# A graph layer's second attention: its softmax, norms and residual sum laid out as a chain over two tiles

## The diff under test

- **x and the biases.** The eviction of the projection adds `b1` (x) in place of the row `proj_b`, and now waits for the load of x. `proj_b` and `lno_b` come in through PE: each of the ten PSUM banks begins with two matmuls of one row (`ones_row` times a row of `rows`). The separate additions of x (L1145) and `xagain_used` go. SP's first pieces of the shared expert wait for the last eviction (`mm_used` 50) instead.
- **The chain.** `dense(1)` on DVE becomes `second()`. The reciprocals of all five tiles are taken at once. For tile c, one operation gives the minimum part straight from PSUM; the maximum part becomes a Relu on ACT, also from PSUM; their sum becomes one operation with the -1 in it. The norm's second row operation takes `x2` in place of `lno_b`, so that L1207 goes. Between the minimum of tile c and the sum of tile c stands the norm and the residual sum of tile c - 1; after the statistics of tile c stands the last norm of tile c - 1. `transposed_lo(3, c - 3)` stands one tile later than before.
- **ACT's order** follows: four copies of probabilities first, then for each tile Relu, Exp, (in the first tile the fifth copy), `transposed_hi(3, c - 3)`, the square root of x2's tile c - 1, that of gnn's tile c. PE waits for the Relu (`elu_max`) where it waited for the minimum.

`dense(0)`, the first attention, only loses its branches for l = 1.

```diff
@@ SP
-            sp.wait_ge(xagain_used, 1)
+            sp.wait_ge(mm_used, 50)
             for q in range(6):
...
@@ ACT, dense(l)
                 if l == 1:
                     for u in range(T):
                         exps(u)
+                    for v in range(PT_SLOTS):
+                        copy_probs(v)
+                    for c in range(T + 1):
+                        if c < T:
+                            act.wait_ge(elu_min[l], c + 1)
+                            pv = ps[0:P, 4 + 2 * (c % 2):6 + 2 * (c % 2), 0:HALF]
+                            act.activation(elu_o2[:, :].rearrange("p (a d) -> p a d", a=2), pv, ACT.Relu,
+                                           scale=rden[:, c, 0:1]).then_inc(elu_max[l], 1)
+                            act.activation(elu_m2[:, :], elu_m2[:, :], ACT.Exp).then_inc(elu_exp[l], 1)
+                        if c == 0:
+                            copy_probs(PT_SLOTS)
+                        if c >= 3:
+                            transposed_hi(3, c - 3)
+                        if c >= 1:
+                            ln_sqrt(3, c - 1)
+                        if c < T:
+                            ln_sqrt(2, c)
+                    return
...
@@ DVE, project(i)
-                    products_out(8 + q, x2, 3, "proj", tiles=(t,))
+                    dve.wait_ge(xagain_loaded, 16 * len(PARTS))
+                    u = 5 * (8 + q) + t
+                    dve.wait_ge(mm_full, u + 1)
+                    dve.tensor_tensor(x2[:, t, q * HALF:(q + 1) * HALF], ps[0:P, u % 4, 0:HALF],
+                                      b1[:, t, q * HALF:(q + 1) * HALF], ALU.add).then_inc(mm_used, 1)
...
@@ DVE, in place of finish(c) and the l == 1 branches of dense
+            def second():
+                dve.wait_ge(mm_used, 50)
+                dve.memset(at[:, :, :, N:TP].bitcast(F32), 0.0)
+                dve.wait_ge(probs_ready[1], T)
+                after(dve.tensor_scalar(rden[:, :, 0:1], den[:, :, 0:1], 1e-30, None, ALU.max))
+                after(dve.reciprocal(rden[:, :, 0:1], rden[:, :, 0:1]))
+                for c in range(T + 1):
+                    if c < T:
+                        dve.wait_ge(agg_full[1], c + 1)
+                        pv = ps[0:P, 4 + 2 * (c % 2):6 + 2 * (c % 2), 0:HALF]
+                        dve.tensor_scalar(elu_m2[:, :].rearrange("p (a d) -> p a d", a=2), pv, rden[:, c, 0:1], 0.0,
+                                          ALU.mult, ALU.min).then_inc(elu_min[1], 1)
+                    if c >= 1:
+                        o = gnn[:, c - 1, :]
+                        ln_rstd(2, c - 1)
+                        after(dve.scalar_tensor_tensor(out=o, in0=o, scalar=mv[:, c - 1, 0:1], in1=rows[0:P, 0, :],
+                                                       op0=ALU.subtract, op1=ALU.mult))
+                        after(dve.scalar_tensor_tensor(out=x2[:, c - 1, :], in0=o, scalar=rstd[:, c - 1:c], in1=x2[:, c - 1, :],
+                                                       op0=ALU.mult, op1=ALU.add))
+                        ln_stats(c - 1, x2[:, c - 1, :])
+                    if c >= 3:
+                        transposed_lo(3, c - 3)
+                    if c < T:
+                        dve.wait_ge(elu_exp[1], c + 1)
+                        dve.wait_ge(elu_max[1], c + 1)
+                        dve.scalar_tensor_tensor(out=gnn[:, c, :], in0=elu_m2[:, :], scalar=-1.0, in1=elu_o2[:, :],
+                                                 op0=ALU.add, op1=ALU.add).then_inc(out_ready[1], 1)
+                        dve.wait_ge(out_ready[1], c + 1)
+                        ln_stats(c, gnn[:, c, :])
+                    if c >= 1:
+                        ln_rstd(3, c - 1)
+                        normalise(c - 1, x2[:, c - 1, :], xf[:, c - 1, :]).then_inc(ln_done, 1)
...
@@ PE, products(q, n)
+                    if q >= 8:
+                        for r in (3, 1):
+                            pe.matmul(ps[0:P, u % 4, 0:HALF], ones_row[:, :], rows[0:1, r, (q - 8) * HALF:(q - 7) * HALF],
+                                      start=r == 3, stop=False)
...
@@ PE, dense(l)
-                            pe.wait_ge(elu_min[l], c - 1)
+                            pe.wait_ge((elu_min, elu_max)[l][l], c - 1)
```

More of the change, by code:

```diff
@@ L723, in exps, with copy_probs @@
                     act.activation(o, i, ACT.Exp, bias=mxv[:, c, h:h + 1]).then_inc(exp_ready[l], 1)
+                def copy_probs(v):
+                    act.wait_ge(pt_full[l], v + 1)
+                    if v >= PT_SLOTS:
+                        act.wait_ge(agg_full[l], v - PT_SLOTS + 1)
+                    m = v % PT_SLOTS
+                    act.copy(pt[:, m * N:(m + 1) * N], pt_psum(v)).then_inc(pt_copied[l], 1)
                 if l == 1:
@@ L730, in dense @@
+                    return
+                for u in range(H * T + OUT_LAG + 2):
+                    if u < H * T:
                         exps(u)
-                    v = u - COPY_LAG[l]
+                    v = u - COPY_LAG
                     if 0 <= v < H * T:
[L733 to L737, removed]
@@ L738, in dense @@
-                    if l == 0 and v == H * T - 1:
+                        copy_probs(v)
+                    if v == H * T - 1:
                         weights_hi([4])
                         transposed_hi(1, 0)
-                    c, rest = divmod(u - ELU_LAG[l] + 1, H)
+                    c, rest = divmod(u - ELU_LAG + 1, H)
                     if rest == 0 and 1 <= c <= T:
-                        elu_m = (elu_m_t, elu_m2)[l][:, :]
                         act.wait_ge(elu_min[l], c)
[L745 to L751, removed]
+                        act.activation(elu_m_t[:, :], elu_m_t[:, :], ACT.Exp).then_inc(elu_exp[l], 1)
+                        if c == T:
@@ L1129, in dense @@
                         probs(u)
-                for u in range(H * T + OUT_LAG[l] + (2 if l == 0 else 0)):
-                    if l == 0 and u < H * T:
+                    second()
+                    return
+                for u in range(H * T + OUT_LAG + 2):
+                    if u < H * T:
                         c, h = divmod(u, H)
@@ L1139, in dense @@
                             joined(c + 1)
[L1140 to L1149, removed]
+                    c, rest = divmod(u - NORM_LAG + 1, H)
+                    if rest == 0 and c == T:
                         weights_lo([4])
@@ L1157, in dense @@
                         pv = ps[0:P, 4 + 2 * (c % 2):6 + 2 * (c % 2), 0:HALF]
[L1158 to L1165, removed]
+                        for b in range(2):
+                            last = dve.tensor_tensor(
+                                elu_o[:, b * HALF:(b + 1) * HALF].rearrange("p (h d) -> p h d", d=DH),
+                                pv[:, b, :].rearrange("p (h d) -> p h d", d=DH),
+                                rden[:, c, 4 * b:4 * b + 4].unsqueeze(2).to_broadcast([P, 4, DH]), ALU.mult)
                         after(last)
                         dve.tensor_scalar(elu_m, elu_o, 0.0, None, ALU.min).then_inc(elu_min[l], 1)
[L1169 to L1175, removed]
+                        dve.scalar_tensor_tensor(out=elu_o, in0=elu_o, scalar=0.0, in1=b1[:, c, :],
+                                                 op0=ALU.max, op1=ALU.add).then_inc(elu_max[l], 1)
+                    c, rest = divmod(u - OUT_LAG + 1, H)
                     if rest == 0 and 1 <= c <= T:
@@ L1214, in _ @@
             dve.wait_ge(counts_ready, 1)
-            dense(0, b1)
+            dense(0)
             for t in range(2, T):
@@ L1617, in _ @@
             pe.wait_ge(gw_lo, 1)
-            pe.wait_ge(elu_min[1], 4)
+            pe.wait_ge(elu_max[1], 4)
             for t in range(3):
```

50 lines of the change are left out of this document (16 added, 34 removed).

## The computation

```
xn  = layernorm(x)
x   = x + gnn(xn) + mix(xn)          # two branches side by side
x   = x + ffn(layernorm(x))          # routed experts and a shared one
gnn(xn):  h   = layernorm(gatv2(xn; 8 heads) + xn) * ln1_w + ln1_b
          out = gatv2(h; 1 head)
          return layernorm(out) * lno_w + lno_b
gatv2:    logits per edge (10625 edges) -> softmax over the edges of a node
          out = elu(sum over edges of alpha * fs[src])
mix:      linear attention; its last step is out @ proj_w.T + proj_b
```

## Where the time went without the edit

| | us |
|---|---|
| median of 3 runs | 1425.2 (1421.56 to 1425.47) |
| the profiled execution, its own time | 1419.24 |
| its span in the trace | 1417.4 |

### Profiler output for the unedited kernel

How to read it: one execution, slowest core, us unless ns; L and a number is a source line. 1 busy time by engine, 2 the same in 40 slices (tenths; PEclk the granted TensorE clock), 3 DMA queues, 4 the chain that set the end, 5 groups by cost and what they waited for, 6 DMA issues and landing times.

```text
span 1417.4 us, 15860 instructions
## 1 busy us (share of the span) xinstructions
PE 1029.6 (73%) x5499; PEld 859.4 (61%) x5499; DVE 943.6 (67%) x1678; ACT 564.3 (40%) x735; POOL 611.8 (43%) x581
## 2 busy tenths in 40 slices
PE   5956455556551677798999999618267998999982
PEld 5954333333330676797778787507245997888871
DVE  6539777777774787543544354475488655999993
ACT  3304333333331788310443434410033323777770
POOL 0026777777773000003777777787400000333330
PEclk9987877866676788899999999858687799999995
DMA  9855666666666641146777766858412126999986
GB/s 337 343 182 167 198 197 196 200 195 198 195 201 162 169 101 60 46 125 218 233 228 222 219 193 192 257 167 243 124 67 66 56 101 238 394 403 406 404 328 178
DMA packets 85033, 290.85 MB, mean 205 GB/s; under 512 B 15970, under 2 KB 37768, under 8 KB 84341
## 3 DMA queue, kind: packets, MB, share of 16 engines
q0 software_dynamic: 34656, 145.11, 33.7%
q1 hardware_dynamic: 46822, 130.71, 27.3%
q10 hardware_dynamic: 3488, 14.16, 2.5%
HBM read 258.31 MB, written 31.62 MB: 205 GB/s over the span
## 4 chain that ended last, share of the span: by engine, by line
POOL 33%; PE 29%; issue 12%; DVE 11%; DMA 9%; ACT 5%; SPq 1%; DVEq 0%; POOLq 0%; ACTq 0%
POOL dense_logits L582 12%; POOL ring_s L571 11%; POOL ring_d L577 9%; PE ps L1435 9%; PE ps L1436 9%; PE ps L1437 9%; DMA ring_d<-table_dst,dst_i 4%; ACT de L723 2%; DVE ring_s L997 1%; DVE stats L887 1%; DMA y_in<-y_rows 1%; DMA dl_b<-dense_logits 1%; DMA dl_a<-dense_logits 1%; PE ps L1526 1%; DVE tree L1098 1%
## 5 line engine op out<-in xcount | busy, mean ns | idle before, releaser
L997 DVE TENSOR_TENSOR ring_s<-ring_s,ring_d 128x776 f32<-128x776 f32 (+1 forms) x168 | 162.0, 964 | 256.9 <-DMA ring_d<-table_dst,dst_i 256.9
L571 POOL DMA_INDIRECT ring_s<-table_src,src_i x168 | 171.2, 1019 | 364.1 <-DVE fd_stage L926 301.6
L1491 PE MATMUL ps<-hot_s,hot_d 128*125 128x512 f16 (+1 forms) x840 | 181.4, 381 | 163.0 <-DVE hot_s L1004 162.8
L1491 PEld LDWEIGHTS ps<-hot_s,hot_d 128*125 128x125 f16 x840 | 114.2, 176 | 230.4 <-DVE hot_s L1004 173.2
L582 POOL DMA_INDIRECT dense_logits<-logits,cell_i x168 | 206.2, 1227 | 51.4 <-issue 50.9
L577 POOL DMA_INDIRECT ring_d<-table_dst,dst_i x168 | 163.9, 976 | 51.2 <-issue 51.2
L697 ACT ACTIVATE hot_d<-iota_h,dst_bias 128x626 f16<-128x626 f16 x84 | 68.6, 816 | 221.7 <-PE ps L1491 221.6
L1435 PE MATMUL ps<-wp,at 128*125 128x384 f32 x300 | 105.5, 352 | 10.9 <-DVE at L910 4.1
L609 POOL COPY gather_i<-lst 128x1 int32 (+1 forms) x16 | 7.4, 462 | 244.0 <-DVE lst L1355 149.0
L1436 PE MATMUL ps<-wp,at 128*125 128x384 f32 x300 | 104.1, 347 | 0.0
L1437 PE MATMUL ps<-wp,at 128*125 128x384 f32 x300 | 103.7, 346 | 0.0
(11 more groups left out here) (248 smaller groups left out, 2333.7 us busy)
## 6 DMA issues: line engine op xcount, KB each, us to landing
eraw<-in_moe_w_dram SPq DMA_DIRECT2D x50, 768.0 KB, 6.6
raw<-in_moe_w_dram SPq DMA_DIRECT2D x44, 768.0 KB, 7.3
dense_logits<-neg ACTq DMA_DIRECT2D x1, 12288.0 KB, 41.1
mix_w<-in_qkv_wT_dram SPq DMA_DIRECT2D x18, 384.0 KB, 6.3
dl_a<-dense_logits SPq DMA_DIRECT2D x2, 2187.5 KB
dl_b<-dense_logits SPq DMA_DIRECT2D x2, 2187.5 KB
y_in<-y_rows SPq DMA_DIRECT2D x5, 672.0 KB
ring_s<-table_src,src_i POOLq DMA_INDIRECT x168, 4.2
```

The costliest lines, as they stand in the source:

```text
L571: pool.indirect_dma_start(out=ring_s[:, j, 0:WL[l]], out_offset=None, in_=table_src[l], in_offset=bass.IndirectOffsetOnAxis(ap=src_i[:, t: ...
L997: dve.tensor_tensor(ring_s[:, j, 0:WL[l]], ring_s[:, j, 0:WL[l]], ring_d[:, j, 0:WL[l]], ALU.add).then_inc(z_ready[l], 1)
L1491: last = pe.matmul(ps[0:P, b, o:o + s1 - s0], hot_d[:, j, c * P:(c + 1) * P], hot_s[:, j, s0:s1], start=start and (n <= 5 or n == 9), stop ...
```

## Measured

Faster: a run takes 0.53% less time than it did.

The changed kernel took 1414.99 us (median of 7 runs, 1413.3 to 1418.6) against 1425.47 (7 runs, 1420.39 to 1431.34) for the kernel before. The ratio on record is 0.9947, with a 95% interval of 0.9922 to 0.9973 (the quotient of the two medians, 0.9926, lies inside it). Two later comparisons of the same kernel gave 0.996 (0.994 to 0.998) and 0.9973 (0.9951 to 0.9994). By the means it is faster by 10.4, 4.5 and 3.0 us, about 5 when the three are weighted by their errors. Three executions that took 1833, 1895 and 5305 us are left out of all means, ratios and errors here.

What follows compares the result with a forecast made beforehand. No one engine was taken to bound the whole: POOL 33%, PE 29%, DVE 11% of the chain. Tile 3 ready 4.0 us earlier plus 2.67 us of waits gone made 6.7, so 1425.2 - 6.7 = 1418.5 us; range 1413 to 1424.5.

Steps and rivals of the forecast that it cites:

- The additions of x are hidden: Ahead of the first aggregate on DVE: removing five additions, about 1.0 us each, gives nothing; uncovered it would give 5.0.
- The wait for x lies in a hole: First of ten evictions in the edge loop: DVE at most some 0.3 us late, POOL about 1 us in hand; taken as 0.
- The slower case for x: Rival in the edge loop: x landing after about 982.8 stalls DVE, then POOL, and lengthens the loop; chance 0.07.
- The rows on PE: Edge loop: 20 one-row matmuls, 6.6 to 13 us in all from above, hidden under PE's 29.32 us idle; taken as 0.
- A: Stage measured in the experiments: PE's first matmul of the projection to DVE's last eviction; 48.2 us before, 51.6 changed.
- The pieces behind the logits: SP's queue: first shared-expert pieces behind the dense logits' loads, taken as 0; rival up to 5.9 us late, chance 0.05.
- The chain: DVE's tiles after the first aggregate: 12.08 us a tile becomes 7.74, or 9.05 with low part and its wait.
- X: Moment when tile 3's normalised tile is ready: 1086.74 before, forecast 1082.75, 4.0 us earlier; shared expert 21.8 us behind it.
- B: Stage from DVE's first operation on the first aggregate to the shared expert's first matmul; 70.8 us before, 62.2 changed.
- The clock: Rival: PE's clock falls before transposes and fourth aggregate, 2.3 us more; gain 4.4, time 1420.8; chance 0.25.
- ACT as the bound: Rival in the chain: a table switch costs twice 1.30 us, 5.8 in all; gain 0.9, time 1424.3; chance 0.06.
- The shift is not passed on: Rival: DVE's splits, ACT's casts or pieces end later than the gate; gain 2 to 4, time about 1422; chance 0.12.

Runs made afterwards that it cites:

- the chain alone: Kernel before with only the chain over two tiles; additions of x and SP's wait kept, no one-row matmuls, lno_b left out: ratio 0.9953 (0.9932 to 0.9975).
- the eviction alone: Kernel before with only one-row matmuls, x in the eviction, no separate additions, SP's wait on the last eviction: ratio 1.0048 (1.0026 to 1.0069).

## Looking back

### Why the prediction was right, point by point

The direction, the forecast of 1418.5 within 3.5 us, and the range held. The mechanism of the chain was right; but two errors of opposite sign lie under the number, so that it came so close is in part luck.

- *The additions of x are hidden.* Right: the chain alone kept them and was as fast.
- *The wait for x lies in a hole.* Right: 0.61 us, and in the other profiles none to 2.4. The slower case for x did not occur.
- *The rows on PE: "I take 0".* **This step failed.** Its size was wrong by counting: the 20 records of an aggregate are ten matmuls in f32, each in two records, so 20 more matmuls are 40 records, 15.5 us at 0.39, and not 6.6 to 13. Its cover was wrong as well. PE's idle 29 us come after the last product; what had to be compared was PE's time for a bank with the gathers' pace, 4.22 us. A bank without rows was below it, 3.2 us (18 records of products, 0.175 us from start to start, in the run without rows); 4.84 is above. The dose shows it: with no, one, two and four matmuls of a row, A was 47 to 51 (over 50 only where DVE adds the biases), 48.2, 51 to 53 and 80.5 us. One of the prediction's own signs, POOL's last scatter not later than before, failed by it (1017.91 against 1011.44; 3.6 us of this are A's later start). The price is 3.4 to 4.8 us of stage A. In the time it is less certain: 0.7 to 2.8 us by the four runs with fewer or no rows beside the same chain, 6.2 by the eviction alone.
- *The pieces behind the logits: 0.* Nearly: 0.3 us.
- *The chain.* Right in its mechanism, and its gain was put a little small: 40.9 us to X against 42.35, since several steps took less from start to start than they were priced at (the minimum 0.93 where the sum has 1.05, the statistics 1.18 for 1.27, the sum of both halves 0.95 for 1.05), and 21.3 against 21.8 behind it. B gave 8.7 us where the sum had 6.7. That PE and not the splits sets the gate's end was right. One reading was loose: the 8.11 us in the earlier trace rows are put down to ACT's copy there; that copy stood behind a square root, which had waited for DVE. The sum does not hang on it.
- *The clock.* Right as a rival: in three of nine profiles it cost 1.7 of the 8.7.
- *ACT as the bound* did not occur: 1.29 us a switch, and a Relu of 0.88 to 0.90 us where 0.94 was put.
- *The shift is not passed on* did not occur as far as the profiles show: from the shared expert to the end it was 306.2 us before and 305.6 after.
- *A first aggregate later against the logits*, one of the signs of being wrong, is open: from the first maximum to the first minimum it was 16.3 us in the one profile of before and 16.6 to 18.1 in the twelve others.

So 8.7 us, less 0.6 for a clock that fell in a third of the profiles, less some 4 for the rows: about 4, where the comparisons give about 5. That in the first one it was 10 us is not explained by these stages. The runs of before alone had medians of 1425.5, 1422.1, 1420.5 and 1416.6 in four comparisons, the last three on different chips; how the gathers of the edge loop differ between them was not studied.

### What to carry to other kernels

A cover is a pace and not a sum of idle time: work added to one side of a pipeline that runs in step is free until its time for one step passes the other side's, and from there costs the difference at every step once the buffers between them have run empty (here DVE waited for PE at every eviction from the seventh bank on). Count in the records of the trace, one source line can be two. A chain of dependent steps on one engine can be put down on paper from starts of successive instructions and comes out within half a microsecond a tile, so a stagger over two tiles can be planned before it is built; what ends up waiting is then the next thing to move, as the fifth copy was.

### What was unexpected in the hardware

The granted clock of PE fell under a PE that was busy without a gap: behind 2.84 to 3.21 us of matmuls with one row the products ran at a mean of 0.50 to 0.70 of the full clock in seven banks of nine, and at 1.00 in two; behind 1.55 us of them they ran at 1.00 in nine of nine. And an idle time of 2.40 or 2.41 us ahead of the transposes left the clock up in six profiles and let it fall in three (aggregate 6.62 against 8.31 us), while 0.47 us left it up in both of the profiles that had it. In the same way an idle time of 2.46 to 2.50 us in the shared expert left it up in eleven profiles and let it fall in two. What decides between the cases was not found.
